# A two-layer graph network on one core: far parts of four blocks interleaved by partition, loaded in 2 KB pieces and stored with a stride

## The diff under test

In `part1` and `part2` the four parts of a group now lie next to each other for each partition. A load of a group takes 2 KB from one place for each partition, where it took four pieces of 512 B. A store of one part writes 128 pieces of 512 B with a stride of 2 KB, where it wrote 64 KB on end. The list of places holds the first row of a part (group x 512 + number in the group) in place of the number of its block, and VectorE works it out once at the start. The bytes that are moved and the zeroing are unchanged.

```diff
@@ setup, VectorE
                     dve.wait_ge(c_far, 96)
-                    nc.vector.tensor_copy(ctl[0:1, 1, NB:NB + XT], locf[:, :])
+                    link(nc.vector.tensor_copy(ctl[0:1, 1, NB:NB + XT], locf[:, :]))
+                    slots = ctl[0:1, 1, NB:NB + XT]
+                    nc.vector.tensor_scalar(ring_j[:, :], slots, 3, None, ALU.bitwise_and).then_inc(c_ch, 1)
+                    count[0] += 1
+                    link(nc.vector.tensor_scalar(ring_g[:, :], slots, 2, 9, ALU.arith_shift_right, ALU.logical_shift_left))
+                    nc.vector.tensor_tensor(slots, ring_g[:, :], ring_j[:, :], ALU.add)
@@ new helpers
+        def spread_rows(part):
+
+            return part.rearrange("b p n -> (b p) n")
+
+        def four_parts(part):
+
+            return part[0:NB].rearrange("b p n -> (b p) n").rearrange("(g p j) n -> g p (j n)", p=P, j=4)
@@ far_sums, store_sums
-                        eng.dma_start(part[bass.ds(place, 1)].rearrange("x p d -> (x p) d"), acc[q5][:, k, :]).then_inc(stored[q5], 16)
+                        eng.dma_start(spread_rows(part)[bass.ds(place, P, 4), :], acc[q5][:, k, :]).then_inc(stored[q5], 16)
@@ both node stages (part1 in the first, part2 in the second)
-            part_g = part1[0:NB].rearrange("(g j) p n -> g p j n", j=K)
+            part_g = four_parts(part1)
-                            sp.dma_start(pt[q][:, :, :], part_g[bass.ds(g, 1)].rearrange("g p j n -> (g p) j n")).then_inc(l_part[q], 16)
+                            sp.dma_start(pt[q][:, :, :].rearrange("p j n -> p (j n)"), part_g[bass.ds(g, 1)].rearrange("g p n -> (g p) n")).then_inc(l_part[q], 16)
```

More of the change, by code:

```diff
@@ L195, in gnn_kernel @@
             endf = sb("endf", [1, XT])
+            ring_j = sb("ring_j", [1, XT], I32)
+            ring_g = sb("ring_g", [1, XT], I32)
             rown_i = sb("rown_i", [P, 1], I32)
@@ L1222, in places_of @@
             _, places = nc.values_load_multi_w_load_instructions(
-                ctl[0:1, 1, bass.ds(first, count)], engines=[kind], min_val=0, max_val=NB + XT - 1,
+                ctl[0:1, 1, bass.ds(first, count)], engines=[kind], min_val=0, max_val=(NB + XT) * P - 4 * P + 3,
                 skip_runtime_bounds_check_because="a block number or the slot's own number behind them")
             return places
+        def spread_rows(part):
+            return part.rearrange("b p n -> (b p) n")
+        def four_parts(part):
+            return part[0:NB].rearrange("b p n -> (b p) n").rearrange("(g p j) n -> g p (j n)", p=P, j=4)
         def far_sums(t, table, part, weighted):
@@ L1766, in gnn_kernel @@
                 out_g = out.rearrange("(g j p) d -> g p j d", j=K, p=P)
-                part_g = part2[0:NB].rearrange("(g j) p n -> g p j n", j=K)
+                part_g = four_parts(part2)
                 with nc.Block() as block:
@@ L1782, in emit @@
                                 held(sp, u_sum, g - 3)
-                                sp.dma_start(pt[q][:, :, :], part_g[bass.ds(g, 1)].rearrange("g p j n -> (g p) j n")).then_inc(u_part[q], 16)
+                                sp.dma_start(pt[q][:, :, :].rearrange("p j n -> p (j n)"), part_g[bass.ds(g, 1)].rearrange("g p n -> (g p) n")).then_inc(u_part[q], 16)
                             if live(3):
```

## The computation

```python
h = relu(layernorm(x))
hW = h @ W                                   # layer 0: attention over all edges
e = leaky_relu((hW @ a1)[src] + (hW @ a2)[dst], 0.2)
x = x + segment_sum(softmax(e)[:, None] * hW[src], dst, 50000)

h = relu(layernorm(x))                       # layer 1: a message for each edge
m = gelu(concat([h[src], h[dst], edge_attr]) @ W1 + b1) @ W2 + b2
agg = segment_sum(m, dst, 50000) / max(count(dst), 1)
upd = gelu(concat([h, agg]) @ U1 + b3) @ U2 + b4
x = x + layernorm(upd + h) * gamma + beta
```

## Baseline

| what | value |
|---|---|
| median of 3 runs | 2904.09 us (2898.49 to 2911.72) |
| the profiled execution | 2905.55 us, span 2903.9 us |
| TensorE busy | 2424.0 us (83%) |
| VectorE busy | 1626.3 us (56%) |
| GpSimd busy | 1693.3 us (58%) |
| DMA | 578.29 MB in 675828 packets, mean 199 GB/s |
| first far stage, first node stage | 703 to 847 us, 847 to 1290 us |
| second far stage, second node stage | 2064 to 2222 us, 2234 to 2900 us |

### One profiled run, no edit

How to read it: one execution, slowest core, us unless ns; L and a number is a source line. 1 busy time by engine, 2 the same in 40 slices (tenths; PEclk the granted TensorE clock), 3 DMA queues, 4 the chain that set the end, 5 groups by cost and what they waited for, 6 DMA issues and landing times. The chain is left out here.

```text
span 2903.9 us, 60428 instructions
## 1 busy us (share of the span) xinstructions
PE 2424.0 (83%) x13916; PEld 1805.0 (62%) x13916; DVE 1626.3 (56%) x6199; ACT 1120.2 (39%) x2563; POOL 1693.3 (58%) x1779
## 2 busy tenths in 40 slices
PE   1298888896658888869999999999665999999996
PEld 1176666686557888855555555555454777777774
DVE  6587677635646666642222222222364788888886
ACT  0198777720004555542222222222100455555554
POOL 5557777711315732237777777777332566666666
PEclk6599999976569999989999999999955999999998
DMA  9488777743559999985555555555455666676664
GB/s 370 136 240 226 209 207 207 209 142 117 166 164 322 339 326 319 324 248 156 153 156 153 152 157 149 157 153 153 112 170 153 191 200 199 199 202 200 199 199 132
DMA packets 675828, 578.29 MB, mean 199 GB/s; under 512 B 69279, under 2 KB 540745, under 8 KB 675716
## 3 DMA queue, kind: packets, MB, share of 16 engines
q1 hardware_dynamic: 530916, 341.46, 41.4%
q0 software_dynamic: 51648, 115.25, 14.4%
q10 hardware_dynamic: 93152, 120.16, 11.6%
HBM read 372.57 MB, written 204.03 MB: 199 GB/s over the span
## 5 line engine op out<-in xcount | busy, mean ns | idle before, releaser
L1634 POOL DMA_INDIRECT got<-part,idx_h x596 | 581.2, 975 | 181.6 <-issue 181.6
L873 POOL DMA_INDIRECT xx<-in_x,idx_t x344 | 330.1, 960 | 130.8 <-issue 102.5
L1713 DVE TENSOR_TENSOR mb<-psM,b2B 128x512 f32<-128x512 f32 x98 | 67.8, 692 | 534.2 <-PE psM L1671 534.2
L1462 POOL DMA_INDIRECT dst<-part,idx_h x188 | 178.6, 950 | 275.0 <-ACT ho L1497 167.2
L903 ACT ACTIVATE hh<-xx,nmr,rstd 128x128 f32<-128x128 f32 x736 | 292.6, 480 | 0.0
L1693 ACT ACTIVATE G<-psH,b1c 128x512 f32<-128x512 f32 x196 | 124.1, 684 | 430.9 <-PE psH L1665 430.9
L1868 ACT ACTIVATE z<-v,nmr,rstd 128x128 f32<-128x128 f32 x392 | 161.5, 482 | 282.4 <-DVE nmr L1895 282.4
L1310 PE MATMUL psAf<-ohf,rowsf 128*128 128x128 f32 x704 | 167.2, 414 | 107.3 <-DMA rowsf<-m_rows 47.3
L1802 POOL TENSOR_TENSOR y<-z,gammaB 128x512 f32<-128x512 f32 x98 | 124.9, 1274 | 212.3 <-DVE o L1906 141.9
L1671 PEld LDWEIGHTS psM<-W2s,G 128*128 128x128 f32 x1568 | 182.3, 191 | 73.5 <-issue 73.5
L1445 PE MATMUL psA<-oh,rows 128*128 128x128 f32 x784 | 159.9, 286 | 81.0 <-DMA pt<-part 57.8
(11 more groups left out here) (283 smaller groups left out, 5367.4 us busy)
## 6 DMA issues: line engine op xcount, KB each, us to landing
pt<-part SPq DMA_DIRECT2D x196, 256.0 KB
part<-ztile ACTq DMA_DIRECT2D x7, 3584.0 KB, 26.6
xx<-in_x SPq DMA_DIRECT2D x98, 256.0 KB
db<-local_rows SPq DMA_DIRECT2D x98, 256.0 KB
h_rows<-hh SPq DMA_DIRECT2D x98, 256.0 KB, 3.2
rows<-h_rows SPq DMA_DIRECT2D x392, 64.0 KB
x<-in_x SPq DMA_DIRECT2D x98, 256.0 KB
x1b<-xo ACTq DMA_DIRECT2D x98, 256.0 KB
```

Source lines behind the costliest of these rows:

```text
L873: nc.gpsimd.indirect_dma_start(out=xx[g % 8][:, 4 + j, :], out_offset=None, in_=x[:, :], in_offset=bass.IndirectOffsetOnAxis(ap=idx_t[:, g ...
L1462: nc.gpsimd.indirect_dma_start(out=tile[:, :], out_offset=None, in_=h1[:, :], in_offset=bass.IndirectOffsetOnAxis(ap=idx_h[:, g, j, 1:2], ...
L1634: nc.gpsimd.indirect_dma_start(out=got[g % 3][:, c, j, :], out_offset=None, in_=h1[:, :], in_offset=bass.IndirectOffsetOnAxis(ap=idx_h[:, ...
```

## Timing with the edit

The kernel needs nearly the same time, 0.42% less.

The changed kernel takes 2890.85 us (median of 6 runs, 2886.92 to 2897.05) against 2904.17 us before (6 runs, 2896.74 to 2911.72). The ratio is 0.9958, with an interval of 0.9942 to 0.9974: faster by about 0.4%.

What follows compares the result with a forecast made beforehand. The prediction took DMA to bound the first node stage and TensorE the second. From 2904 us it took 6 for the load, 0 for the second node stage and added 2 for setup: 2900 us, between 2874 and 2922 us.

Steps and rivals of the forecast that it cites:

- only the first node stage can gain: Node stages: a cheaper load helps only the first, where DMA is full; the second, where TensorE never rests, counts 0.
- The term for the load: First node stage: loading parts in 2 KB pieces instead of 512 B was counted as 6 us saved.
- a bound of 24 us: First node stage: at most 30 ns saved per 2 KB piece, 128 pieces, 16 engines, 98 loads.
- DMA busy throughout: First node stage: DMA engines busy throughout at 325 to 329 GB/s, while TensorE waits 57.1 and 21.4 us for parts.
- The step on GpSimd's stores: Far stages: four times as many packets, perhaps 36 us more issue time per stage, hidden in GpSimd's 85.9 us wait; net 0.
- the forecast's way to a slower kernel: Far stages: strided stores land later, VectorE's waits grow by half to 112 us, giving 2937 us; slower by over 0.5%: 0.17.
- The setup: Kernel start: working out the list of places on VectorE adds at most 2 us.
- the three small operations: Kernel start: three small VectorE operations, adding at most 2 us.

## Afterwards

### Why the prediction was right, and where it was mis-sized

The forecast of 2900 us, between 2874 and 2922 us and most likely within 0.5% of before, held: 2890.85 us, 0.42% less.

**The cause.** A load piece of 2 KB takes the DMA engines 96 ns in the first node stage, where the four pieces of 512 B took 4 x 28.6 = 114 ns. 18 ns x 128 pieces / 16 engines x 98 steps is 14.1 us, and this stage shrank from 445.9 to 431.2 us, by 14.7. With only the loads changed and the stores left as they were it took 431.3 us. With SyncE, which issues every load of this stage, relieved of three of its six issues per step and of a register load, the old and the new layout still differ, 421.1 against 405.8 us, though their issues then have the same least lengths: there the 15.3 us are the engines' time for the pieces.

In the changed kernel itself SyncE waits for nothing in this stage, so the saving shows as shorter instructions of SyncE: 14.0 us less in 90 steps, as the steps lost. Two things shorten them. The issue of the 2 KB load is 51 ns shorter at its least (383 to 332 ns, in the second node stage too, where the DMA engines are not full), which is 5.0 us in 98 steps. The rest, of which the untouched load of `x` has the most (median 512 to 384 ns), fits DMA engines that have room sooner. How the 14.7 us divide between the two is not shown.

**That only the first node stage can gain was right.** In the second one TensorE is busy for 469.28 of 470.00 us. The DMA share there fell from 0.69 to 0.65, and the stage took 670.0 and then 671.4 us.

**The term for the load was mis-sized: 6 us counted, 14.7 measured.** The prediction took 119 ns for a 2 KB read from the kernel's last 20 us, where SyncE issues only one kind of load, and concluded that it costs what four reads of 512 B cost (110 ns). It then set a bound of 24 us by the 2 KB writes (80 ns) and counted 6. By its own 119 ns the term would have been 0 or a small loss; no row gives the 6, and that the sum came out within 10 us owes much to the effect being small beside a range of 48 us. The 119 ns was read rightly as a mean (118 ns packet by packet), but of another state of the engines. The 2 KB reads have a median of 84 ns in both places, and a few long ones raise the mean: 5% took over 341 ns in those last 20 us, and over 116 ns in the first node stage after the change, where the mean is 96 ns. The bound was the better guide: the writes took 88 ns on average.

The Trainium skill, on its page "DMA: Bandwidth & Descriptors", section "Specifications", puts the least transfer for line rate at 512 B. This case's trace doesn't agree: a 512 B packet moved 512 / 28.6 = 18 B/ns and a 2 KB one 2048 / 96.2 = 21 B/ns. The same page, in "Why small descriptors are slow (HBM only)", gives each packet a fixed overhead of about 3 cycles beside one for each 32 B. By it four packets of 512 B are 76 cycles and one of 2 KB is 67, an estimate of 12% saved. The trace has the same direction, 114 against 96 ns, or 16%.

**What the prediction did not see is that SyncE's stream is a limit of that stage.** It read "DMA busy throughout" as the whole story. With the part load as two issues of 64 partitions each, the same bytes and the same pieces, the stage was 60.7 us longer (491.9 us). With it as two issues in 512 B pieces the DMA share fell to 0.93, and the stage took 513.1 us, 67.2 us more than the kernel before, whose pieces had the same size. With one load of the edge rows in place of four and their register load it fell by 25 us, with the old layout (421.1 us) and with the new one (405.8 us). With `x` in 2 KB pieces as well the changed kernel's stage fell only 6.7 us further (424.5 us), as the issues had come down to medians of 336 and 345 ns, near their least of 332.

**The step on GpSimd's stores failed, without harm.** Four times as many packets were forecast for its queue, and an issue near 950 ns was allowed for. It moved 5.77 MB in 2816 packets in the first far stage before and after, and its issue stayed at a median of 540 ns. The 2 KB per packet that the step started from was a mean of two kinds: 1408 packets of 4 KB and 1408 of 4 B. Strided stores did not land later either: VectorE's waits for them were 36.0 and 38.6 us before and 32.6 and 41.5 us after, so the forecast's way to a slower kernel, stores that land later, stayed shut.

**The setup** grew by 0.8 us in these two traces (694.7 to 695.5 us), inside the 2 us allowed. The kernels with the three small operations took 692.9 to 696.3 us up to the first far stage and those without 690.9 to 694.7 us, so their cost is within the scatter.

### What to carry to other kernels

Where the DMA engines are full, join pieces of 512 B into 2 KB on the loading side and let the stores take the stride: here 18 ns less for each 2 KB, and no cost on the stores that these runs can tell. A busy DMA share near 1 does not say that the DMA engines alone set the pace. Look at the issuing queue too: if it never waits, it may be a limit beside them, and fewer issues (here 25 us for one in place of four and a register load) can be worth more than larger pieces. Take the price of a packet from the stage in question and by its size, with its median beside its mean, and not from a quiet stretch of the kernel.

### What the runs showed of the hardware

- The length of an issue on SyncE is no constant. The same load of `x` had a median of 373, 384, 448, 462, 512 and 792 ns in these kernels, and the single 2 KB load of `pt` one of 333 and of 2194 ns. The longest came at the highest DMA shares (1.09 and 1.11), but the 448 and 462 ns came at lower ones (0.99 and 0.93 in 1000:1150), so room on the DMA engines is not all of it.
- The least issue of `pt` was 383 ns in the kernel before (512 pieces of 512 B) and 332 ns in the one after (128 pieces of 2 KB), in both node stages.
- Two issues of 64 partitions took 479 ns each, where one of 128 partitions took 333 ns, though less data was moved per second (296 against 339 GB/s). What makes them longer stays open.
- GpSimd's queue counted the same 51648 packets with stores of 64 KB on end and with stores of 512 B at a stride of 2 KB. In the trace a 64 KB store of this queue is 16 packets of 4 KB and 16 of 4 B in either case.
